# A decoder layer on one core: PE turns gated products before rows, the second sort is spread over 16 blocks, and ACT normalises most results

## The chip, the cores and the metric

The kernel runs on one core of a Trainium2 chip. The core has four compute engines with in-order queues of their own: PE (TensorE, matrix products and transposes), DVE (VectorE), ACT (ScalarE) and POOL (GpSimd). SP (SyncE) only issues DMAs here. The engines are ordered against each other by semaphores that the kernel waits for by hand. The metric is the device time of one execution in microseconds (us), the median of several runs.

## What is computed

The input is 64 sequences of 64 tokens with 128 features, 4096 tokens. The layer is a causal self-attention with 16 heads, a cross-attention with 16 heads of 64, and a mixture of experts, each with its residual and a layer norm behind it. The part that the change touches is the last one:

```python
gates = sigmoid(xf @ Wg)                       # 4096 x 8
vals, idx = top_k(gates, 2); vals = vals / vals.sum(-1)
shared = silu(xf @ Ws1) * (xf @ Ws3) @ Ws2     # one shared expert, 128 -> 256 -> 128
h = silu(xf @ We1[e]) * (xf @ We3[e])          # eight routed experts
routed = sum over the two chosen e of vals * (h @ We2[e])
out = (shared + routed) / 3
x = layernorm(x + out)
```

All of it is in float32. Only the two chosen experts of a token are computed: tokens are sorted by expert.

## The kernel before

The 4096 tokens are 32 tiles of 128 (`PAIRS`). They are sorted in two parts (`SPLIT`), of 18 and 14 tiles. A sort counts the tokens of each expert, gives every token two positions in a list in DRAM (`x_sorted`) that is cut into blocks of 128 rows, each of one expert, and POOL sends the rows there with indirect DMAs. The first part has 43 blocks and the second 35 (`BLOCKS`). SP loads them back in chunks (`CHUNKS`).

The expert stage is one loop over n from 0 to 109 (`N` = 110), here called step n. Steps 0 to 9 are the shared expert of tiles 0 to 9 (`FRONT`), steps 10 to 52 the blocks of the first part, 53 to 87 those of the second part, and 88 to 109 the shared expert of tiles 10 to 31. In a routed step the expert's number is read into a register, and the weights are addressed with it. In the others the address is fixed. In step n each engine does this, in this order:

- PE: `up(n)` (L1159 to L1161, three products 128x512 of split operands), the leftovers of the stage before in the first steps and, in step `RANKED`, the rank sums of the second sort (`drain`), `down(n-2)` (L1180, L1181), `rows_in(n+2)`, a transpose of the rows (L1148), and `turn_hidden(n-1)`, two transposes of the gated product (L1170). There is one PSUM bank each for the turned rows, the turned product and the result of `down`. `down(n-2)` waits until `ht(n-2)` is there and until DVE has taken the result of `down(n-3)`.
- ACT: `silu(n)` (L1619), leftovers, `x_high(n+2)`, the high half of the turned rows (L1613), and `hidden_in(n-1)`, the copy of the turned product to `ht` (L1625).
- DVE: `mul(n)`, the gated product (L1392), `take(n-2)`, the result of `down` out of PSUM (L1398 for a block, L1403 for a shared tile), and `x_low(n+2)`, the low half of the rows (L1385). Behind these it does whatever is listed for step n: a stage of the second sort (`sorting`, behind semaphore waits between all its instructions), `routed(t)`, the two additions of a token's weighted results (L1419), `z_statistics` (L1427), `z_variance` (L1431), and `x3(t)`, the final normalisation of a tile (L1453).
- POOL: once the second part's positions are there (`PLACED`), 28 indirect DMAs that send its rows (L561), then 36 that bring the first part's results back, and, once all second-part results are in DRAM, 28 that bring those back (`bring_back`, L1710).

The second sort runs in steps `RANKED` - 4 to `RANKED` + 2, which is 9 to 15. `exp_logits` on ACT, in step 9, feeds it; it needs another activation table, and `silu` needs its own again after it. Behind the loop the results are finished in four groups of tiles (`LAST`): 0 to 9, 10 to 22, 23 to 28 and 29 to 31. The first group's reciprocal root comes from POOL. For the others ACT loads the table of Sqrt after the last `hidden_in`, takes the root (L1679), and DVE refines its reciprocal (`z_root`, five dependent instructions, L1437 to L1446). All 32 `x3` are on DVE: tiles 0 to 9 in steps 90 to 99, the rest from step 112 on. SP stores each group when it is complete, and the program ends with the last store.

Of the kernel before, what the change touches and what calls it, by code (L numbers as in the profile page):

```python
# [402 lines left out]
PLACED = 29  # L403
# [79 lines left out]
def second_expert(nc, then, r, h):  # L483
    without_best(nc, then, r, h)
    largest_gate(nc, then, r, h, 1)
    first_of_largest(nc, then, r, h, 1)
# [51 lines left out]
def positions(nc, then, r, h):  # L538

    n = h["size"]  # L540
    then(nc.vector.tensor_tensor(h["rank"][:, :, :], h["rank"][:, :, :], over_keys(r["start"][:, :], n), ALU.add))
    for k, chosen in enumerate(("sel", "pick")):
        then(nc.vector.tensor_tensor(r["place"][:, 0:n, :], h[chosen][:, :, :], h["rank"][:, :, :].rearrange("p e t -> p t e"),
                                     ALU.mult))
        then(nc.vector.tensor_reduce(h["pos_f"][:, k, :], r["place"][:, 0:n, :], AX.X, ALU.add))
    then(nc.vector.tensor_copy(h["pos"][:, :, :], h["pos_f"][:, :, :]))  # L546
# [232 lines left out]
def lasting_memory(sb):  # L779
# [7 lines left out]
              "z_rstd": sb("ff_z_rstd", [P, PAIRS]), "z_check": sb("ff_z_check", [P, PAIRS]), "first_total": sb("ff_first_total", [P, D])})  # L787
# [10 lines left out]
def cross_and_experts(nc, sem, const, sa, pr, load_first, load_rest, m, fm, total, ps, ctx, cn, cn_in, act, mean, rstd, ident, wqk, wvu, bk, y_bias, power, eps, one, ff,  # L798
# [7 lines left out]
    gated, hidden, ht, z_stats, z_moments, z_rstd, z_check = (m[n] for n in (  # L806
        "gated", "hidden", "ht", "z_stats", "z_moments", "z_rstd", "z_check"))
# [9 lines left out]
                                     "var", "eps", "rstd", "root", "newton", "x3", "stored")}  # L817
# [9 lines left out]
    LAST = [range(0, FRONT), range(FRONT, 23), range(23, 29), range(29, 32)]  # L827
# [86 lines left out]
    with nc.Block() as block:  # L914

        @block.sync
        def _(sp):
# [53 lines left out]
            for ts in LAST:  # L971
                sp.wait_ge(f["x3"], ts.stop)
# [4 lines left out]
        def _(pe):  # L977
# [257 lines left out]
            for n in range(N + 2):  # L1235
# [5 lines left out]
                if n >= 2:  # L1241
                    down(n - 2, e[n - 2])
                if n + 2 < N:
                    rows_in(n + 2)
                if 1 <= n <= N:
                    turn_hidden(n - 1)

        @block.vector
        def _(dve):
# [84 lines left out]
            def body(i):  # L1334
# [33 lines left out]
                if i == FIRST_SORT:  # L1368
                    sort(0, second_expert, count_tokens)
                if i == FIRST_SORT + 1:  # L1370
                    sort(0, positions)
# [61 lines left out]
            def z_root(n):  # L1433
# [4 lines left out]
                dve.wait_ge(f["newton"], 4 * n - 3)  # L1438
# [433 lines left out]
```

## Time and profile before

| | us |
|---|---|
| median of 3 runs | 688.25 (687.84 to 688.41) |
| the profiled execution | 688.02 |
| its span, first to last instruction | 686.3 |
| PE's busy time | 640.5 |
| DVE's busy time | 542.9 |
| ACT's busy time | 414.7 |
| POOL's busy time | 314.9 |

The profile is one execution. Its span is 1.7 us shorter than its time. The granted clock of TensorE was 0.978 of full speed over the span. "PE" are products, "PEld" the weight loads ahead of them, each of which holds the next operand for one product or transpose. A timeline row is one instruction (or several in a row), with its start and its duration, and in brackets how long the engine had been idle before it and what ended that.

### The profile page before, as it was taken

What the parts mean: (1) busy time and instruction counts of PE and PEld (TensorE: products, weight loads), DVE (VectorE), ACT (ScalarE), POOL (GpSimd) and SP (SyncE); (2) the same over time, 40 slices, a digit from 0 to 9 for tenths busy, and PEclk for the clock granted to TensorE, in tenths of its full rate; (3) what the DMA queues carried; (4) which work ended last, traced back from release to release, by engine and by line L of the source; (5) the groups of instructions that cost most, each with busy time, mean ns of one, the idle gap of its engine ahead of it and who ended that gap; (6) DMA issues with size and microseconds to landing.
All of it is one profiled execution on the core that took longest, in us unless ns stands there. A gap on an engine that the chain in (4) does not pass through costs nothing.

```text
span 686.3 us, 25727 instructions
## 1 busy us (share of the span) xinstructions
PE 640.5 (93%) x10344; PEld 545.1 (79%) x10344; DVE 542.9 (79%) x1406; ACT 414.7 (60%) x978; POOL 314.9 (46%) x320
## 2 busy tenths in 40 slices
PE   6999999999899999999999999998979999999990
PEld 3777777778799999999999988997857777777870
DVE  7899999974698877887797999876585555787887
ACT  3677776652666666666666665666556555565650
POOL 4457666534443224332222214777317601774671
PEclk9999999997999999999999999999999999999995
DMA  8222121000400000000000000111513362333133
GB/s 264 85 64 64 47 64 53 4 2 26 109 11 26 25 26 25 26 3 10 11 10 11 10 11 18 36 33 37 156 42 91 101 165 55 84 84 89 52 93 100
DMA packets 52066, 38.10 MB, mean 56 GB/s; under 512 B 3952, under 2 KB 48496, under 8 KB 51952
## 3 DMA queue, kind: packets, MB, share of 16 engines
q1 hardware_dynamic: 47856, 28.07, 14.3%
q0 software_dynamic: 4096, 8.40, 4.2%
q8 instruction: 86, 1.41, 0.9%
q14 instruction: 28, 0.23, 0.1%
HBM read 19.94 MB, written 16.52 MB: 53 GB/s over the span
## 4 chain that ended last, share of the span: by engine, by line
PE 80%; DVE 15%; ACT 2%; issue 2%; ACTq 0%; POOL 0%; DVEq 0%; POOLq 0%
PE banks L1180 5%; PE banks L1029 5%; PE banks L1002 5%; PE banks L170 5%; PE banks L1003 4%; PE banks L1004 4%; PE banks L226 4%; PE banks L1039 3%; PE banks L1161 3%; PE banks L1050 3%; PE banks L1159 3%; PE banks L147 3%; PE banks L1160 3%; PE banks L1181 3%; PE banks L1170 3%; DVE ca_top L1276 3%
## 5 line engine op out<-in xcount | busy, mean ns | idle before, releaser
L1686 POOL TENSOR_TENSOR ca_prob<-ca_prob,ca_rsum 128x1024 f32<-128x1024 f32 x32 | 60.9, 1904 | 162.8 <-DVE ca_rsum L1288 162.8
L322 POOL TENSOR_TENSOR sa_prob<-sa_logit,sa_top 128x512 f32<-128x512 f32 x64 | 65.4, 1043 | 57.2 <-DVE sa_top L270 54.2
L1710 POOL DMA_INDIRECT ff_back<-y_sorted,rt_pos x64 | 61.1, 954 | 63.0 <-DMA y_sorted<-ff_rows 44.1
L1392 DVE TENSOR_TENSOR ff_hidden<-ff_gated,banks 128x256 f32<-128x256 f32 x110 | 46.2, 420 | 48.4 <-ACT ff_gated L1619 47.5
L561 POOL DMA_INDIRECT x_sorted<-act,rt_pos x64 | 62.1, 971 | 42.2 <-DVE rt_pos L546 24.0
L1002 PE MATMUL banks<-ca_t_hi,ca_wqk 128*128 128x256 f32 x256 | 78.1, 305 | 3.5 <-issue 2.0
L1003 PE MATMUL banks<-ca_t_hi,ca_wqk 128*128 128x256 f32 x256 | 73.4, 287 | 0.0
L1004 PE MATMUL banks<-ca_t_lo,ca_wqk 128*128 128x256 f32 x256 | 73.2, 286 | 0.0
L1180 PEld LDWEIGHTS banks<-w,ff_ht 128*128 128x128 f32 x220 | 32.8, 188 | 41.0 <-issue 32.6
L1556 ACT ACTIVATE ca_o<-banks 128x512 fp32r<-128x512 f32 x64 | 34.8, 595 | 50.6 <-PE banks L1050 50.6
L1619 ACT ACTIVATE ff_gated<-banks 128x256 f32<-128x256 f32 x110 | 42.2, 384 | 32.9 <-PE banks L1161 32.8
L1276 DVE TENSOR_REDUCE ca_top<-banks 128x8 f32<-128x512 f32 x64 | 41.0, 683 | 25.2 <-PE banks L1029 25.1
L1180 PE MATMUL banks<-w,ff_ht 128*128 (+1 forms) x220 | 51.8, 317 | 9.0 <-issue 3.5
L371 ACT ACTIVATE sa_pt<-banks 128x512 f32<-128x512 f32 x64 | 34.8, 595 | 39.6 <-PE banks L226 39.6
L1613 ACT ACTIVATE ca_t_hi<-banks 128x128 fp32r<-128x128 f32 x110 | 30.5, 277 | 40.1 <-PE banks L1148 40.0
L1002 PEld LDWEIGHTS banks<-ca_t_hi,ca_wqk 128*128 128x128 f32 x256 | 49.7, 194 | 6.2 <-issue 2.2
L1293 DVE TENSOR_TENSOR ca_o<-banks,ca_o 128x512 fp32r<-128x512 f32 x64 | 41.1, 684 | 15.7 <-ACT ca_o L1556 15.5
L1159 PE MATMUL banks<-w_hi,ca_t_hi 128*128 (+1 forms) x110 | 52.7, 479 | 0.0
L1269 DVE TENSOR_TENSOR ca_qk<-banks,bk 128x512 f32<-128x512 f32 x64 | 43.1, 674 | 8.9 <-PE banks L1004 7.5
L1003 PEld LDWEIGHTS banks<-ca_t_hi,ca_wqk 128*128 128x128 f32 x256 | 49.8, 195 | 0.0
L1004 PEld LDWEIGHTS banks<-ca_t_lo,ca_wqk 128*128 128x128 f32 x256 | 49.6, 194 | 0.0
L264 DVE TENSOR_TENSOR sa_logit<-banks,table 128x1024 f32<-128x1024 f32 x32 | 39.2, 1225 | 12.2 <-PE banks L147 12.2
(222 smaller groups left out, 1959.1 us busy)
## 6 DMA issues: line engine op xcount, KB each, us to landing
x_sorted<-zeros SPq DMA_DIRECT2D x9, 512.0 KB, 3.0
ff_rows<-x_sorted SPq DMA_DIRECT2D x8, 512.0 KB, 6.1
y_sorted<-ff_rows SPq DMA_DIRECT2D x8, 512.0 KB, 3.3
ca_cn<-in_ctx SPq DMA_DIRECT2D x16, 128.0 KB, 2.2
ca_w_raw<-in_L_ffn_We SPq DMA_DIRECT2D x16, 128.0 KB, 2.2
w<-in_L_ffn_We SPq DMA_DIRECT2D x2, 512.0 KB, 5.3
x_sorted<-act,rt_pos POOLq DMA_INDIRECT x64, 2.2
ff_back<-y_sorted,rt_pos POOLq DMA_INDIRECT x64, 2.6
```

The costliest lines, as they stand in the source:

```text
L322: nc.gpsimd.tensor_tensor(heads(prob[:, i % 2, part]), heads(logit[:, i % 2, part]), over_keys(top[:, i % 2, hs]), ALU.subtract).then_inc( ...
L561: nc.gpsimd.indirect_dma_start(h["x"], bass.IndirectOffsetOnAxis(h["pos"][:, k, at:at + 1], 0), act[:, t, :], None).then_inc(h["sent"], 16)
L1002: nc.tensor.matmul(to, hi[:, w], x_hi, start=True, stop=False)
L1003: nc.tensor.matmul(to, lo[:, w], x_hi, start=False, stop=False)
L1004: ins = nc.tensor.matmul(to, hi[:, w], x_lo, start=False, stop=True)
L1159: nc.tensor.matmul(u, x_hi, w_hi, start=True, stop=False)
L1180: nc.tensor.matmul(y, ht[:, n % 2, 0:P], w2[:, ds(e, 1), 0, :], start=True, stop=False)
L1269: nc.vector.tensor_tensor(k[:, 2 * n:2 * n + 2, :], bank("k", n)[:, :].rearrange("p (c t) -> p c t", c=2), over_keys(bk[:, 2 * n:2 * n + 2 ...
L1276: nc.vector.tensor_reduce(top[:, p, 8 * side:8 * side + 8], heads(ps_s[side][:, :]), AX.X, ALU.max).then_inc(s["top"], 1)
L1392: nc.vector.tensor_tensor(hidden[:, n % 2, :], gated[:, n % 2, :], ps_u[n % 2][:, FF:2 * FF], ALU.mult).then_inc(f["mul"], 1)
L1686: nc.gpsimd.tensor_tensor(heads(prob[:, p, :]), heads(prob[:, p, :]), over_keys(rsum[:, p, :]), ALU.mult).then_inc(s["norm"], 1)
L1710: nc.gpsimd.indirect_dma_start(back[half][:, kth, t, :], None, h["y"], bass.IndirectOffsetOnAxis(h["pos"][:, kth, t:t + 1], 0)).then_inc(h ...
```

## The change

Four things change.

1. In a step, PE does `turn_hidden(n-1)` before `rows_in(n+2)`, and ACT does `hidden_in(n-1)` before `x_high(n+2)`.
2. The second sort is cut into more stages, `RANKED` is 18 instead of 13, and the stages lie in steps 10, 12, 13, 15 to 18, 20, 21, 23 and 25. The gates' weights are computed after the positions, so that `PLACED` of this part is 25 instead of 29 instructions. `exp_logits` stays in step 9. The first sort has the same instructions in the same order.
3. The final normalisation goes to ACT as an Identity with scale and bias for 24 tiles, and stays on DVE for eight (20 to 25, 29 and 31). The bias is a new vector, minus mean times reciprocal root (`shift`, one DVE instruction for each group). Tiles 0 to 9 are done on ACT in steps 90, 92 and so on to 108.
4. The groups are 0 to 9, 10 to 25, 26 to 29 and 30, 31. The table of Sqrt is loaded right behind `silu(109)`, ahead of `hidden_in(108)`, instead of after `hidden_in(109)`.

```diff
@@ sorting, second part
-            sorting = {RANKED - 4: (best_gate, best_expert), RANKED - 3: (second_expert,), RANKED - 2: (count_tokens,),
-                       RANKED - 1: (own_rank, gate_values), RANKED: (expert_blocks,), RANKED + 1: (positions,), RANKED + 2: (block_experts,)}
+            sorting = {RANKED - 8: (best_gate,), RANKED - 6: (best_expert,), RANKED - 5: (second_gate,), RANKED - 3: (second_expert,),
+                       RANKED - 2: (count_tokens,), RANKED - 1: (own_rank,), RANKED: (expert_blocks,), RANKED + 2: (first_positions,),
+                       RANKED + 3: (second_positions,), RANKED + 5: (gate_values,), RANKED + 7: (block_experts,)}
-PLACED = 29
+PLACED = (29, 25)
-RANKED = 13
+RANKED = 18
@@ the last groups
-    LAST = [range(0, FRONT), range(FRONT, 23), range(23, 29), range(29, 32)]
+    LAST = [range(0, FRONT), range(FRONT, 26), range(26, 30), range(30, 32)]
+    BY_DVE = [(), tuple(range(20, 26)), (29,), (31,)]
+    BY_ACT = [tuple(u for u in ts if u not in BY_DVE[g]) for g, ts in enumerate(LAST)]
-    X3_AT = [FRONT + ROUTED + 2 + t for t in range(FRONT)] + [N + 2 + t // 3 for t in range(13)]
-    X3_AT += [N + 7] * 3 + [N + 8] * 3 + [N + 10] * 3
+    SHIFT_AT = ROUTED + FRONT + 1
+    X3_AT = [SHIFT_AT + 1 + 2 * u for u in range(FRONT)]
+    ROOT_AT = [N + 2, N + 7, N + 11]
+    X3_DVE_AT = {N + 3: (20, 21), N + 4: (22,), N + 5: (23, 24), N + 6: (25,), N + 7: (29,), N + 11: (31,)}
@@ PE, in step n
                     down(n - 2, e[n - 2])
+                if 1 <= n <= N:
+                    turn_hidden(n - 1)
                 if n + 2 < N:
                     rows_in(n + 2)
-                if 1 <= n <= N:
-                    turn_hidden(n - 1)
@@ DVE
+                nc.vector.tensor_tensor(root, root, check, ALU.mult).then_inc(f["newton"], 1)
+                dve.wait_ge(f["newton"], 5 * n)
+                shift(n)
+            def shift(n):
+                ts = slice(LAST[n].start, LAST[n].stop)
+                nc.vector.scalar_tensor_tensor(out=z_shift[:, ts], in0=z_moments[:, ts, 0], scalar=-1.0, in1=z_rstd[:, ts],
+                                               op0=ALU.mult, op1=ALU.mult).then_inc(f["shift"], 1)
@@ ACT
+            def x3(u):
+                actv.wait_ge(f["shift"], [u in ts for ts in LAST].index(True) + 1)
+                nc.scalar.activation(total[:, u, :], summed(u), ACT.Identity, bias=z_shift[:, u:u + 1],
+                                     scale=z_rstd[:, u:u + 1]).then_inc(f["x3"], 1)
             for n in range(N + 1):
                 if n < N:
                     silu(n)
+                if n == N - 1:
+                    actv.preload_act_table(ACT.Sqrt)
                 drain(n)
+                if n >= 1:
+                    hidden_in(n - 1)
                 if n + 2 < N:
                     x_high(n + 2)
-                if n >= 1:
-                    hidden_in(n - 1)
-            actv.preload_act_table(ACT.Sqrt)
-            for ts in LAST[1:]:
-                actv.wait_ge(f["var"], ts.stop)
-                nc.scalar.activation(z_rstd[:, ts.start:ts.stop], z_moments[:, ts.start:ts.stop, 1], ACT.Sqrt,
-                                     bias=eps[:, 0:1]).then_inc(f["root"], 1)
+                if n in X3_AT:
+                    x3(X3_AT.index(n))
+            for g, ts in enumerate(LAST):
+                if g:
+                    actv.wait_ge(f["var"], ts.stop)
+                    nc.scalar.activation(z_rstd[:, ts.start:ts.stop], z_moments[:, ts.start:ts.stop, 1], ACT.Sqrt,
+                                         bias=eps[:, 0:1]).then_inc(f["root"], 1)
+                    for u in BY_ACT[g]:
+                        x3(u)
```

## Rows read from the trace of the kernel before

**Rows 1.** The page: busy time, share of the span, instructions of each engine
```profile
PE 640.5 (93%) x10344; PEld 545.1 (79%) x10344; DVE 542.9 (79%) x1406; ACT 414.7 (60%) x978; POOL 314.9 (46%) x320
```

**Rows 2.** L1159, once a step: count, ns min/median/max, first and last start, stretch by stretch
```profile
L1159 PE MATMUL banks<-w_hi,ca_t_hi x18: 474/478/482, 496.6 to 529.7; 128*128 x18
...
L1159 PE MATMUL banks<-w_hi,ca_t_hi x34: 474/477/482, 529.7 to 585.2; 128*128 x34
...
L1159 PE MATMUL banks<-w_hi,ca_t_hi x29: 474/477/483, 586.9 to 633.5; 128*128 x27, 128*128 128x512 f32 x2
...
L1159 PE MATMUL banks<-w_hi,ca_t_hi x8: 474/476/483, 635.1 to 645.7; 128*128 128x512 f32 x8
...
L1159 PE MATMUL banks<-w_hi,ca_t_hi x12: 474/477/483, 647.2 to 665.0; 128*128 128x512 f32 x12
```

**Rows 3.** The timeline of a plain routed step (start, us, engine, line)
```profile
542.33 0.30 PEld L1180 LDWEIGHTS banks<-w,ff_ht 128*128 128x128 f32 x2 [0.29 <-issue]
...
542.88 0.27 PE L1148 MATMUL banks<-ident,ff_rows 128*128 128x128 f32 x1
...
542.99 0.38 PE L1170 MATMUL banks<-ident,ff_hidden 128*128 128x128 f32 x2
...
543.10 0.19 PEld L1159 LDWEIGHTS banks<-w_hi,ca_t_hi 128*128 128x128 f32 x1
...
543.19 0.28 ACT L1613 ACTIVATE ca_t_hi<-banks 128x128 fp32r<-128x128 f32 x1 [0.29 <-PE banks L1148]
...
543.41 0.38 ACT L1625 ACTIVATE ff_ht<-banks 128x256 f32<-128x256 f32 x1
...
543.50 0.29 DVE L1385 TENSOR_TENSOR ca_t_lo<-banks,ca_t_hi 128x128 fp32r<-128x128 f32 x1
...
543.93 0.30 PEld L1180 LDWEIGHTS banks<-w,ff_ht 128*128 128x128 f32 x2 [0.29 <-issue]
...
544.11 0.38 ACT L1619 ACTIVATE ff_gated<-banks 128x256 f32<-128x256 f32 x1 [0.32 <-PE banks L1161]
...
544.53 0.42 DVE L1392 TENSOR_TENSOR ff_hidden<-ff_gated,banks 128x256 f32<-128x256 f32 x1 [0.73 <-ACT ff_gated L1619]
...
544.87 0.28 DVE L1398 COPY ff_rows<-banks 128x128 f32<-128x128 f32 x1
```

**Rows 4.** The timeline in the second sort: a late take and the load behind it
```profile
508.87 0.28 DVE L1398 COPY x_first<-banks 128x128 f32<-128x128 f32 x1
...
509.39 0.30 PEld L1180 LDWEIGHTS banks<-w,ff_ht 128*128 128x128 f32 x2 [0.83 <-issue]
```

**Rows 5.** The timeline of DVE: the stage of step 13, and the product behind it
```profile
507.10 0.17 DVE L522 COPY rt_ranks<-banks 128x16 f32<-128x16 f32 x1
...
508.53 0.42 DVE L1392 TENSOR_TENSOR ff_hidden<-ff_gated,banks 128x256 f32<-128x256 f32 x1
```

**Rows 6.** The timeline of DVE: the additions of a tile, up to the product behind
```profile
597.52 0.73 DVE L1419 SCALAR_TENSOR_TENSOR ff_total<-ff_back,rt_weight,ff_total 128x128 f32<-128x128 f32 x2
...
598.37 0.40 DVE L1392 TENSOR_TENSOR ff_hidden<-ff_gated,banks 128x256 f32<-128x256 f32 x1
```

**Rows 7.** The timeline of ACT: the load of a table
```profile
498.08 1.28 ACT L1619 ACT_TABLE_LOAD   x1
```

**Rows 8.** The end: DVE's groups by line from 660 us, then the timeline
```profile
L1453 DVE SCALAR_TENSOR_TENSOR ff_total<-ff_total,ff_z_moments,ff_z_rstd 128x128 f32<-128x128 f32 x22 | 6.4, 343 | 0.1
...
669.31 0.29 DVE L1403 SCALAR_TENSOR_TENSOR ff_total<-banks,act 128x128 f32<-128x128 f32 x1 [0.91 <-PE banks L1181]
...
679.49 0.73 DVE L1419 SCALAR_TENSOR_TENSOR ff_total<-ff_back,rt_weight,ff_total 128x128 f32<-128x128 f32 x2
...
683.77 0.37 SPq L973 DMA_DIRECT2D out<-ff_total  x1
```

**Rows 9.** The page's DMA issues (us to landing), and POOL's last one
```profile
ff_back<-y_sorted,rt_pos POOLq DMA_INDIRECT x64, 2.6
...
672.09 0.96 POOL L1710 DMA_INDIRECT ff_back<-y_sorted,rt_pos  x1 [0.30 <-issue]
```

More of the change, by code:

```diff
@@ L480, in best_expert, with second_gate, second_expert @@
     first_of_largest(nc, then, r, h, 0)
-def second_expert(nc, then, r, h):
+def second_gate(nc, then, r, h):
     without_best(nc, then, r, h)
     largest_gate(nc, then, r, h, 1)
+def second_expert(nc, then, r, h):
     first_of_largest(nc, then, r, h, 1)
@@ L535, in expert_blocks, with ranks_in_blocks, place, first_positions @@
                                         op0=ALU.mult, op1=ALU.add))
-def positions(nc, then, r, h):
+def ranks_in_blocks(nc, then, r, h):
+    then(nc.vector.tensor_tensor(h["rank"][:, :, :], h["rank"][:, :, :], over_keys(r["start"][:, :], h["size"]), ALU.add))
+def place(nc, then, r, h, k):
     n = h["size"]
[L541 to L545, printed above, removed]
+    then(nc.vector.tensor_tensor(r["place"][:, 0:n, :], h["pick" if k else "sel"][:, :, :],
+                                 h["rank"][:, :, :].rearrange("p e t -> p t e"), ALU.mult))
+    then(nc.vector.tensor_reduce(h["pos_f"][:, k, :], r["place"][:, 0:n, :], AX.X, ALU.add))
+def first_positions(nc, then, r, h):
+    ranks_in_blocks(nc, then, r, h)
+    place(nc, then, r, h, 0)
+def second_positions(nc, then, r, h):
+    place(nc, then, r, h, 1)
     then(nc.vector.tensor_copy(h["pos"][:, :, :], h["pos_f"][:, :, :]))
@@ L805, in cross_and_experts @@
         "v", "prob", "pt", "o_hilo", "t_hi", "t_lo", "top", "rsum", "yt", "x2t", "y_stats", "moments", "y_rstd", "w_raw"))
-    gated, hidden, ht, z_stats, z_moments, z_rstd, z_check = (m[n] for n in (
-        "gated", "hidden", "ht", "z_stats", "z_moments", "z_rstd", "z_check"))
+    gated, hidden, ht, z_stats, z_moments, z_rstd, z_check, z_shift = (m[n] for n in (
+        "gated", "hidden", "ht", "z_stats", "z_moments", "z_rstd", "z_check", "z_shift"))
     back = fm["back"]
@@ L816, in cross_and_experts @@
     f = {n: sem("ff_" + n) for n in ("up", "silu", "mul", "h_ps", "ht", "down", "y", "xt_ps", "hi", "lo", "part", "sum", "st",
-                                     "var", "eps", "rstd", "root", "newton", "x3", "stored")}
+                                     "var", "eps", "rstd", "root", "newton", "shift", "x3", "x3_dve", "stored")}
     x_in = [[sem(f"ff_x_in{n}_{c}") for c in range(len(CHUNKS[n]))] for n in range(2)]
@@ L970, in _ @@
                 keep(1, c)
-            for ts in LAST:
-                sp.wait_ge(f["x3"], ts.stop)
+            for g, ts in enumerate(LAST):
+                sp.wait_ge(f["x3"], sum(len(us) for us in BY_ACT[:g + 1]))
+                if BY_DVE[g]:
+                    sp.wait_ge(f["x3_dve"], sum(len(us) for us in BY_DVE[:g + 1]))
                 sp.dma_start(out[:, ts.start:ts.stop, :], total[:, ts.start:ts.stop, :]).then_inc(f["stored"], 16)
@@ L1368, in body @@
                 if i == FIRST_SORT:
-                    sort(0, second_expert, count_tokens)
+                    sort(0, second_gate, second_expert, count_tokens)
                 if i == FIRST_SORT + 1:
-                    sort(0, positions)
+                    sort(0, first_positions, second_positions)
                 softmax_in(i, 0)
@@ L1503, in _ @@
             x_low(1)
-            for n in range(max(X3_AT) + 1):
+            for n in range(ROOT_AT[-1] + 1):
                 if n < N:
@@ L1515, in _ @@
                 if n in sorting:
-                    if n == RANKED - 4:
+                    if n == RANKED - 8:
                         dve.wait_ge(halves[1]["l_exp"], 1)
@@ L1526, in _ @@
                         z_statistics(u)
-                for u in range(PAIRS):
-                    if X3_AT[u] == n:
-                        x3(u)
+                if n == SHIFT_AT:
+                    dve.wait_ge(f["rstd"], 1)
+                    shift(0)
+                if n in ROOT_AT:
+                    z_root(ROOT_AT.index(n) + 1)
+                for u in X3_DVE_AT.get(n, ()):
+                    x3(u)
         @block.scalar
@@ L1642, in drain @@
                     output(last, late_bank("y", last))
-                if n == RANKED - 4:
+                if n == RANKED - 9:
                     exp_logits(halves[1])
```

24 lines of the change are left out of this document (11 added, 13 removed).

## The prediction

> **What bounds the kernel now.** I read the page first: PE is busy for 93% of the span, DVE for 79% and ACT for 60% [rows 1]. That doesn't say what one step of the expert stage waits for, so the next view is the one line that occurs once in a step, stretch by stretch [rows 2]. The 34 steps 27 to 60 take 57.2 us, 1.68 each, the 29 steps 61 to 89 take 48.2, the eight steps 90 to 97 take 12.1, 1.51 each, and the 11 from 98 take 17.8. The 17 steps 10 to 26, with the second sort, take 33.1, 1.95 each. A plain step between them takes 1.60: the load L1180 starts at 542.33 and again at 543.93 [rows 3]. The excess over 1.60 in steps 27 to 89 is mostly short stalls that the profile puts down to PE's own issue; I keep them.
>
> Three loops run through a step [rows 3]. I count from the start of L1180's load.
>
> Loop 1, the product. L1170 starts 0.66 later, ACT's copy to ht 0.42 after that and lasts 0.38, and the next L1180 load starts 0.14 after its end: 0.66 + 0.42 + 0.38 + 0.14 = 1.60. That is the whole step, so this loop binds, though the row's bracket says "issue".
>
> Loop 2, the result bank. From L1180 to L1159 0.77, from there to silu 1.01, silu and the gap behind it 0.42, the product 0.34 until take starts, take 0.28. From a late take's end to the load is 0.24 (509.15 to 509.39) [rows 4]. Sum 3.06, for two steps, so a step can't be under 1.53 by this one.
>
> Loop 3, the rows. L1385, the low half, starts 1.17 after L1180. DVE then does its extra work X of that step, then the product and take for the next. With 0.21 for the low half (0.29 less the 0.08 by which DVE's instructions overlap), 0.34, 0.28 and 0.24, two steps take at least 1.17 + 1.07 + X = 2.24 + X. At 1.60 a step, X is free up to 0.96.
>
> Behind the loop DVE binds: from take(109) at 669.31 to the last store it works nearly without a gap, and 22 normalisations there are 6.4 us of it [rows 8].
>
> **The swap on PE and ACT.** L1170 starts 0.11 earlier, as L1148 (0.11 before it, 542.88 to 542.99) is now behind it. Loop 1 becomes 1.49. Loop 2 is unchanged and binds at 1.53. The cover that ends is loop 3's: x_high now queues on ACT behind the copy to ht. L1170 starts at 0.55, the copy at 0.97, x_high 0.32 later at 1.29, the low half at 1.60 instead of 1.17. Two steps now take 2.67 + X, and at 3.06 for two steps X is free only up to 0.39. Queued behind x_high are the next silu and, through DVE, take and PE's `down`.
>
> Steps 27 to 60 have no X: 34 times 0.065 is 2.1 us gained. If PE's own issue already takes 1.60 the gain is 0, if loop 2 is looser than rows 4 say it is up to 34 times 0.11, 3.7. I take 2.1, as rows 4 are of the same two instructions.
>
> Steps 61 to 89: 18 of the 29 carry two additions, X = 0.73, or 0.85 where statistics follow them [rows 6]. Pairs then need 3.40 to 3.52. With no step under 1.49, walking the 18 places one after the other gives 48.3 us, or 1.66 a step. Before, the plain steps are 46.4 and 1.8 are the other stalls [rows 2], of which I let half hide under the new ones: 48.3 + 0.9 = 49.2, against 48.2, a loss of 1.0 (between a loss of 2.8, nothing hidden and every pair late, and a gain of 1.5 if loop 3 isn't as tight as counted).
>
> Steps 90 to 97: fixed addresses make a step 0.09 shorter [rows 2]. Loop 2 gives 1.48, ACT's normalisation in every second step 0.02 more: 0.1 gained. Steps 98 to 104 have X of 0.95 (additions, statistics, a variance): 2.58 + 0.95 is 3.53 for two, 12.4 for seven; the other four at 1.5, and 0.2 for ACT: 18.6 against 17.8, a loss of 0.8. Taking three normalisations from DVE here frees nothing that binds.
>
> **The sort.** The stage of step 13 takes 1.43 (507.10 to 508.53), seven instructions with the copy ahead of them [rows 5], about 0.25 each when chained. Its eleven new stages have two to seven of them, 0.3 to 1.4 us. Before, with X free up to 0.96 but lumps up to 2.5 us in one step and no free step between, they made the 17 steps 5.9 us longer than 27.2. After, all but one of the stages are over 0.39, so nearly each costs, but by less: walking the pairs I get 4.3 us. With 17 times 1.53 = 26.0, about 2.0 for leftovers and ACT's two table loads of 1.28 [rows 7], which stay, and 0.5 of issue stall: 32.8 against 33.1, a gain of 0.3 (bounds: a loss of 1.0, a gain of 3). The positions come in step 21, not 14, some 11 us later. POOL then has 28 sends; it waited over 30 us for the first part's results afterwards. SP issues the second part's first load only after them, at about 560, and step 51 reads it at 570: it is covered by some 3 us.
>
> **The end.** Fourteen normalisations leave DVE: 14 times 0.27 (6.4 / 22, less overlap) is 3.8 us. Three shifts of 0.2 come in, 0.6. The trace of before shows no such activation on ACT from SBUF with pointers for scale and bias. It costs between 0.28, a copy of 128x128, and 0.38, one of twice the width [rows 3], and each pointer may add to it; I take 0.38 apart. Ten of them stand between the first shift and the second root, so the root is about 0.35 late for DVE. The Sqrt table load of 1.28 now stands ahead of hidden_in(108): this copy ends 1.0 later, and take(109) with it, on which DVE waits. 3.8 - 0.6 - 0.35 - 0.95 = 1.9 us gained. POOL doesn't decide: its last DMA is issued at 672.09 and lands 2.6 later [rows 9], while DVE gets to that tile at 679.49 [rows 8].
>
> **Two rules of the Trainium skill.** The rows price a table load at 1.28 and show silu directly behind it [rows 7]. The Trainium skill (ScalarE: Activation LUTs, What ACT_TABLE_LOAD costs) adds a drain of about 1.38 us to a switch, and gives an activation with two pointers about 0.48 us for 128 elements, of which 0.09 overlap. The trace doesn't show the drain. By that rule the end would gain 1.4 us less.
>
> The rows show VectorE at 0.34 for one normalisation [rows 8]. The Trainium skill (ScalarE: Activation LUTs, Rules for kernel authors) says to leave multiplications and additions to VectorE. It speaks against the move, which pays only because DVE has a queue there and ACT none.
>
> **Sum.** 0.3 + 2.1 - 1.0 + 0.1 - 0.8 + 1.9 = 2.6 us. The profiled execution is 688.0, so 685.4; the median stands 0.2 above it: 685.6.
>
> **Rivals.** A, loop 3 and loop 2 have more slack than counted, and the step falls to 1.49 all through: 3.7 in steps 27 to 60, 1.5 in 61 to 89, 1.5 in the sort, 1.9 at the end, 8.6 us: 680. For it speaks that the steps with additions show no delay now; against it, that rows 4's 0.24 is measured. Chance 0.20.
>
> The rows show that a load can start while the product before it runs (L1159's at 543.10 while L1170 lasts until 543.37) [rows 3]. The Trainium skill (TensorE: Matmul & The Clock Gate) says that PE pulls weight loads ahead of running products; with `ht` early enough L1180's load would hide too. It is a way in which A could come about.
>
> B, slower: the late low half. If PE's issue of the register-addressed loads holds the plain step at 1.60, the swap gains nothing there, while each DVE extra still meets 2.67 + X. X is then free up to 0.53, and the losses are 2.4 in steps 61 to 89, 1.0 in the sort, 0.8 in 98 to 104, less 1.9 at the end: 2.3 us slower, 690.5. It decides from the point where loop 1 gives less than about 0.03 a step. For it: the bracket says "issue" for every one of these loads. Chance 0.18.
>
> C, the end doesn't shorten: the chain from ACT's ten normalisations to the second root, or the table load, costs as much as DVE saves. 688.25 - 0.7 = 687.5. Chance 0.18.
>
> **How the numbers follow.** The forecast has 0.44, with a range of its own of 684.0 to 687.5. A measurement can tell 0.2%, 1.4 us, from no change, so the border of faster is 686.9. Of the forecast 0.33 lies below it and 0.11 within; A is faster; of C 0.04 is faster and 0.14 within; B is slower. Faster 0.57, same 0.25, slower 0.18. The range reaches half into A and half into B: 681.0 to 690.2.
>
> **What would show it.** Right: plain steps of 1.53 to 1.54 in 30 to 60; L1385 1.6 after L1180; in steps 61 to 89 an alternation of about 1.5 and 1.9; the sort's steps 10 to 26 near 32.8 us in all; ht of step 108 1.3 late; routed(31) about 1.5 to 2 us earlier, and 5.9 us from its start to the end of the span. Wrong: plain steps of 1.60 (B) or under 1.50 (A), steps with additions as short as the others, or a second root that waits for ACT by over 1 us.

## The result, and the profile after

| | before | after |
|---|---|---|
| median | 688.24 us (687.84 to 688.41) | 684.47 us (683.71 to 684.76) |
| ratio | | 0.995, 95% interval 0.9937 to 0.9962 |
| span of the profiled execution | 686.3 us | 683.0 us |

The change makes the kernel 3.8 us faster, 0.5% of its time; 685.6 was predicted, 2.6 us faster. The busy times answer to [rows 1]: DVE lost 3.8 us of work, ACT gained 3.3, PE's is the same. From the page of after:

```profile
PE 640.5 (94%) x10344; PEld 545.9 (80%) x10344; DVE 539.1 (79%) x1386; ACT 418.0 (61%) x1002; POOL 314.9 (46%) x320
```

The first product of a step, now L1182, answers to [rows 2], with the same columns. The first of the 18 is step 10, the last step 27:

```profile
L1182 PE MATMUL banks<-w_hi,ca_t_hi x18: 476/477/487, 496.5 to 528.6; 128*128 x18
...
L1182 PE MATMUL banks<-w_hi,ca_t_hi x34: 475/478/487, 528.6 to 583.5; 128*128 x34
...
L1182 PE MATMUL banks<-w_hi,ca_t_hi x29: 474/477/487, 585.2 to 631.7; 128*128 x27, 128*128 128x512 f32 x2
...
L1182 PE MATMUL banks<-w_hi,ca_t_hi x8: 475/481/482, 633.4 to 644.0; 128*128 128x512 f32 x8
...
L1182 PE MATMUL banks<-w_hi,ca_t_hi x12: 475/478/482, 645.5 to 663.4; 128*128 128x512 f32 x12
```

A stretch is taken from the start of its first step to the start of the next stretch's first step (to a hundredth). All sums are of spans:

| steps | before | after | gained | predicted |
|---|---|---|---|---|
| up to 9 | | | 0.1 | 0 |
| 10 to 26 | 33.17 | 32.16 | 1.0 | 0.3 |
| 27 to 60 | 57.13 | 56.52 | 0.6 | 2.1 |
| 61 to 89 | 48.25 | 48.29 | 0.0 | -1.0 |
| 90 to 97 | 12.11 | 12.06 | 0.05 | 0.1 |
| 98 to 108 | 17.79 | 17.89 | -0.1 | -0.8 |
| 109 to the end | 21.26 | 19.62 | 1.6 | 1.9 |

The sum of the column is 3.3, the difference of the spans of the two profiled executions; the medians are 3.8 apart. So the total came out near the forecast while two of its terms, the plain steps and the steps with additions, were wrong with opposite signs. That is luck.

A stretch's time is from one profiled execution. How far it can vary shows in swap_only and undo_sort below, which do the same work in steps 10 to 26: 33.60 and 34.24.

A plain step of after, from its timeline; it answers to [rows 3]:

```profile
549.83 0.30 PEld L1203 LDWEIGHTS banks<-w,ff_ht 128*128 128x128 f32 x2 [0.29 <-issue]
...
550.76 0.28 DVE L1421 COPY ff_rows<-banks 128x128 f32<-128x128 f32 x1
550.79 0.38 ACT L1657 ACTIVATE ff_ht<-banks 128x256 f32<-128x256 f32 x1 [0.40 <-PE banks L1193]
...
550.95 0.19 PEld L1184 LDWEIGHTS banks<-w_hi,ca_t_lo 128*128 128x128 f32 x1
...
551.38 0.29 DVE L1408 TENSOR_TENSOR ca_t_lo<-banks,ca_t_hi 128x128 fp32r<-128x128 f32 x1 [0.33 <-ACT ca_t_hi L1645]
551.46 0.30 PEld L1203 LDWEIGHTS banks<-w,ff_ht 128*128 128x128 f32 x2 [0.32 <-issue]
```

The low half, L1408, starts 1.55 behind L1203's load, as the 1.60 of the prediction had it. But the copy to `ht` is over at 551.17 and take at 551.04, and the load that needs both comes only at 551.46. Neither loop 1 nor loop 2 is what it waits for.

Step 27 isn't a plain step in after. The sort's last stage is listed for step 25 and takes until 529.17 on DVE, and `take` is late behind it:

```profile
528.51 0.45 DVE L571 TENSOR_REDUCE rt_expert<-rt_taken 128x35 f32<-128x280 f32 x1
...
529.54 0.28 DVE L1421 COPY ff_rows<-banks 128x128 f32<-128x128 f32 x1
...
530.07 0.30 PEld L1203 LDWEIGHTS banks<-w,ff_ht 128*128 128x128 f32 x2 [0.93 <-issue]
```

Step 27 takes 2.23 instead of 1.60. The 33 steps 28 to 60 take 54.29 instead of 55.54, and their median hardly moves, 1.60 to 1.59.

DVE's waits in 615 to 668 us of after (total us, times, longest) show the price of the swap:

```profile
DVE ca_t_lo L1408 <- ACT ca_t_hi L1645: 5.4, 18, 0.5
DVE ff_hidden L1415 <- ACT ff_gated L1651: 2.6, 9, 0.4
```

Before, DVE never waited for the high half there, and for silu it waited 6.6 us:

```profile
DVE ff_hidden L1392 <- ACT ff_gated L1619: 6.6, 16, 0.7
```

The end, from the timeline of after; it answers to [rows 8]:

```profile
664.78 1.28 ACT L1709 ACT_TABLE_LOAD   x1
666.08 0.38 ACT L1657 ACTIVATE ff_ht<-banks 128x256 f32<-128x256 f32 x1
...
668.67 0.29 DVE L1426 SCALAR_TENSOR_TENSOR ff_total<-banks,act 128x128 f32<-128x128 f32 x1 [0.91 <-PE banks L1204]
...
671.78 3.96 ACT L1661 ACTIVATE ff_total<-ff_total,ff_z_shift,ff_z_rstd 128x128 f32<-128x128 f32 x10 [3.71 <-DVE ff_z_shift L1475]
...
675.96 0.18 DVE L1460 RECIPROCAL ff_z_rstd<-ff_z_rstd 128x4 f32<-128x4 f32 x1 [0.55 <-ACT ff_z_rstd L1720]
...
677.43 0.73 DVE L1442 SCALAR_TENSOR_TENSOR ff_total<-ff_back,rt_weight,ff_total 128x128 f32<-128x128 f32 x2
...
680.78 0.37 SPq L996 DMA_DIRECT2D out<-ff_total  x1
```

The ten normalisations on ACT take 3.96 us, and DVE waits 0.55 for the root behind them (0.35 predicted). `routed(31)` starts at 677.43, 2.06 earlier than before, and 5.57 from the end of the span (5.9 predicted).

### The profile page after: what moved, and what is told of

Same layout as the page of the kernel before. It is cut to its first block, busy times and chain, and to the rows that moved or that the text cites. A ratio compares the mean times of both kernels' runs of the same rounds, so it can differ in the third digit from the quotient of the medians.

```text
span 683.0 us, 25734 instructions
## 1 busy us (share of the span) xinstructions
PE 640.5 (94%) x10344; PEld 545.9 (80%) x10344; DVE 539.1 (79%) x1386; ACT 418.0 (61%) x1002; POOL 314.9 (46%) x320
## 4 chain that ended last, share of the span: by engine, by line
PE 81%; DVE 13%; ACT 3%; issue 2%; ACTq 0%; POOL 0%; DVEq 0%; POOLq 0%
PE banks L1203 5%; PE banks L1052 5%; PE banks L1025 5%; PE banks L170 5%; PE banks L1026 4%; PE banks L1027 4%; PE banks L226 4%; PE banks L1062 4%; PE banks L147 3%; PE banks L1204 3%; PE banks L1184 3%; PE banks L1182 3%; PE banks L1183 3%; PE banks L1193 3%; DVE ca_top L1299 3%; PE banks L1073 3%
## 5 line engine op out<-in xcount | busy, mean ns | idle before, releaser
L1657 ACT ACTIVATE ff_ht<-banks 128x256 f32<-128x256 f32 x110 | 42.3, 385 | 50.4 <-PE banks L1193 50.1
L1203 PEld LDWEIGHTS banks<-w,ff_ht 128*128 128x128 f32 x220 | 33.2, 188 | 39.8 <-issue 29.8
L1203 PE MATMUL banks<-w,ff_ht 128*128 (+1 forms) x220 | 49.9, 308 | 8.6 <-ACT ff_ht L1657 2.1
L1408 DVE TENSOR_TENSOR ca_t_lo<-banks,ca_t_hi 128x128 fp32r<-128x128 f32 x110 | 31.9, 290 | 30.5 <-ACT ca_t_hi L1645 29.6
L1182 PE MATMUL banks<-w_hi,ca_t_hi 128*128 (+1 forms) x110 | 53.0, 481 | 0.0
```

The costliest lines, as they stand in the source:

```text
L1182: nc.tensor.matmul(u, x_hi, w_hi, start=True, stop=False)
L1203: nc.tensor.matmul(y, ht[:, n % 2, 0:P], w2[:, ds(e, 1), 0, :], start=True, stop=False)
```

## The experiments

Each is given with its ratio to the kernel before, run on the same chip, and with its stretches as above. Between runs on different chips the ratios are compared, not the medians.

| | ratio (interval) | 10-26 | 27-60 | 61-89 | 98-108 | 109 on | span |
|---|---|---|---|---|---|---|---|
| before | 1 | 33.17 | 57.13 | 48.25 | 17.79 | 21.26 | 686.3 |
| after | 0.995 (0.9937 to 0.9962) | 32.16 | 56.52 | 48.29 | 17.89 | 19.62 | 683.0 |
| undo_swap | 0.9943 (0.9924 to 0.9962) | 30.69 | 57.06 | 48.37 | 17.22 | 19.59 | 681.2 |
| undo_sort | 0.999 (0.9976 to 1.0004) | 34.23 | 56.63 | 48.81 | 17.88 | 19.65 | 685.4 |
| end_only | 0.9979 (0.9964 to 0.9994) | 33.20 | 57.19 | 48.22 | 17.81 | 19.84 | 685.2 |
| swap_only | 1.003 (1.0018 to 1.0042) | 33.60 | 56.62 | 48.73 | 18.44 | 21.71 | 687.8 |
| fixed_after | one run | 31.29 | 50.72 | 45.84 | 17.88 | 19.76 | 675.8 |
| fixed_unswapped | one run | 29.49 | 51.90 | 44.01 | 17.19 | 19.65 | 671.4 |
| read_only | one run | 31.28 | 51.86 | 45.81 | 17.88 | 19.70 | 674.7 |
| late_read | 1.0101 (1.0084 to 1.0119) | 33.47 | 61.63 | 51.01 | 17.92 | 19.61 | 692.9 |
| two_banks | 0.9914 (0.9894 to 0.9933) | 31.64 | 56.91 | 46.44 | 16.83 | 19.85 | 679.7 |
| two_banks_unswapped | 0.9922 (0.9908 to 0.9935) | 30.69 | 56.99 | 48.09 | 16.82 | 19.60 | 680.8 |
| two_banks_sqrt_last | 0.9902 (0.9886 to 0.9917) | 31.72 | 56.77 | 46.44 | 16.81 | 19.85 | 680.0 |
| mid_read | 1.0211 (1.019 to 1.0232) | 35.14 | 66.97 | 54.32 | 17.57 | 20.33 | 702.2 |

### The parts alone

**undo_swap**: the change without the swap.

```diff
-                if 1 <= n <= N:
-                    turn_hidden(n - 1)
                 if n + 2 < N:
                     rows_in(n + 2)
+                if 1 <= n <= N:
+                    turn_hidden(n - 1)
...
-                if n >= 1:
-                    hidden_in(n - 1)
                 if n + 2 < N:
                     x_high(n + 2)
+                if n >= 1:
+                    hidden_in(n - 1)
```

> The changed kernel with the swap alone undone: PE turns the rows before the gated product again, and ACT does x_high before the copy to ht. The sort's new stages and the new end stay. My theory (three loops, two steps take 2.24 + X with the old order and 2.67 + X with the new): plain steps 27 to 60 go back to 1.60, 57.1 us instead of 56.5; the sort's stages, all but two below the free 0.96, cost almost nothing: the 17 steps 10 to 26 take 30 to 31 us instead of 32.2; steps 61 to 89 stay at 48.2; steps 98 to 108 at 17.5 to 17.9. Sum: 0.5 to 1.5 us faster than the changed kernel, so 683.0 to 684.0. Rival (the swap is what the change gains in the steps): slower than the changed kernel by 1 to 2 us, 685.5 to 686.5, with steps 10 to 26 no shorter than 32.

**undo_sort**: the change with the old places and groups of the sort's stages.

```diff
-            sorting = {RANKED - 8: (best_gate,), RANKED - 6: (best_expert,), RANKED - 5: (second_gate,), RANKED - 3: (second_expert,),
-                       RANKED - 2: (count_tokens,), RANKED - 1: (own_rank,), RANKED: (expert_blocks,), RANKED + 2: (first_positions,),
-                       RANKED + 3: (second_positions,), RANKED + 5: (gate_values,), RANKED + 7: (block_experts,)}
+            sorting = {RANKED - 4: (best_gate, best_expert), RANKED - 3: (second_gate, second_expert), RANKED - 2: (count_tokens,),
+                       RANKED - 1: (own_rank, gate_values), RANKED: (expert_blocks,), RANKED + 1: (first_positions, second_positions),
+                       RANKED + 2: (block_experts,)}
...
-RANKED = 18
+RANKED = 13
```

> The changed kernel with the sort's stages back in steps 9 to 15. Swap and end stay. My theory: with X free only up to 0.39 the lumps of 0.8 to 2.5 us cost more than they did with the old order: steps 10 to 26 take 34 to 35 us instead of 32.2, and the whole is 1.5 to 3 us slower than the changed kernel, 686 to 687.5. Rival (the dealing out brings nothing, because the DVE work of the sort is the same in sum): within 0.7 us of the changed kernel.

**end_only**: both undone, so that only the normalisation on ACT, the new groups and the early table load are left.

> The kernel before with the new end alone: groups, normalisations on ACT, shift, table load behind silu(109). Order of PE and ACT and the sort's stages as before. My theory: 1.7 us gained behind step 109 and nothing elsewhere, 686.3 to 686.8. Rival (taking the first ten normalisations from DVE in steps 90 to 99 shortens those steps, 1.81 and 1.90 us at most before): 1 us more, 685.3 to 685.8.

**swap_only**: the kernel before with the swap.

```diff
-                if n + 2 < N:
-                    rows_in(n + 2)
                 if 1 <= n <= N:
                     turn_hidden(n - 1)
+                if n + 2 < N:
+                    rows_in(n + 2)
...
-                if n + 2 < N:
-                    x_high(n + 2)
                 if n >= 1:
                     hidden_in(n - 1)
+                if n + 2 < N:
+                    x_high(n + 2)
```

> The kernel before with the swap alone. My theory: 0.6 us gained in steps 27 to 60, 0 to 1 lost in steps 61 to 89, 1 to 2 lost in the sort's steps 9 to 18, 0 to 0.8 lost in steps 98 to 108, where DVE has the normalisations too: 0.5 to 3 us slower than before, 688.7 to 691. Rival (the swap shortens the steps by itself): 0.6 to 3 us faster than before.

The first product's rows of undo_swap, steps 10 to 26 and 27 to 60:

```profile
L1182 PE MATMUL banks<-w_hi,ca_t_hi x17: 476/478/482, 496.2 to 525.3; 128*128 x17
...
L1182 PE MATMUL banks<-w_hi,ca_t_hi x34: 475/478/487, 526.9 to 582.2; 128*128 x34
```

Step 27 starts at 526.9, against 528.6 in after. Three things follow.

The swap alone makes the kernel slower, by 0.3% and clear of 1. Inside the change it isn't worth its place either: without it the ratio is 0.9943, whose interval overlaps that of after, and the span of the one profiled execution is 1.8 shorter. By stretch, undo_swap against after, the swap gains 0.5 in steps 27 to 60 and costs 1.5 in the sort and 0.7 in steps 98 to 108. With the sort's old places it costs less there, 0.4 (before to swap_only, where 1 to 2 was expected) or 1.0 (end_only to undo_sort).

The sort's new places are the largest part. From end_only to undo_swap the 17 steps go from 33.20 to 30.69, 2.5 gained; with the swap, from undo_sort to after, 2.1. The late low half takes 1.5 of this back.

The end gains 1.4 to 1.6 from step 109 on (21.26 to 19.84, 21.26 to 19.62).

### What holds the plain step

The row of after left 0.29 between `ht` and the load. Two suspects were in the text: the result bank, and PE's own issue.

**fixed_after**: the expert's number is not read, and is a constant of the block's number. So the routed results are computed with other weights than the reference's; the work is the same.

```diff
-                return pe.value_load(halves[half]["expert"][0:1, b:b + 1], min_val=0, max_val=E)
+                return b % E
```

> The changed kernel with the expert of a block fixed in the program (block number modulo 8), so that PE reads no register and computes no address. The products use other weights than the reference; the work is the same in size. Theory 'issue': in the changed kernel PE's own issue holds the plain steps at 1.49 to 1.65 us; without it they become 1.47 to 1.48, as steps 93 to 99 are, and the 34 steps 27 to 60 take about 50.5 us instead of 56.5. Theory 'data' (loop 2, take, is what holds them): 1.53 to 1.55 remain, 52.5 us or more.

**fixed_unswapped**: the same on undo_swap, with the same weights left out.

> The changed kernel with the swap undone and the experts fixed (no read, no address arithmetic, other weights than the reference). Loop 1 with a fixed address is 1.51 us, as the steps 91 to 99 of the kernel before show, so steps 27 to 60 take 51.4 us, 0.7 more than with the swap; steps 61 to 89, with X now free only up to 0.9, about 44.5, at least 1 us less than the 45.8 with the swap.

**read_only**: the number is read, and the constant is used; other weights again.

```diff
-                return pe.value_load(halves[half]["expert"][0:1, b:b + 1], min_val=0, max_val=E)
+                pe.value_load(halves[half]["expert"][0:1, b:b + 1], min_val=0, max_val=E)
+                return b % E
```

> The changed kernel in which PE reads the expert number of each block but does not use it; the weights' addresses are fixed (block number modulo 8), so the products use other weights than the reference. With neither, steps 27 to 60 took 50.7 us, with both 56.5. If the read is what costs: 54 us or more. If the address arithmetic is: 52 or less.

The 34 steps fall from 56.52 to 50.72. Step 27 still takes 2.2, and the other 33 take 1.46 to 1.49 each, without a stall. The timeline of fixed_after:

```profile
550.98 0.38 ACT L1657 ACTIVATE ff_ht<-banks 128x256 f32<-128x256 f32 x1 [0.28 <-PE banks L1193]
...
551.12 0.19 PEld L1184 LDWEIGHTS banks<-w_hi,ca_t_lo 128*128 128x128 f32 x1
...
551.47 0.31 PEld L1203 LDWEIGHTS banks<-w,ff_ht 128*128 128x128 f32 x2 [0.16 <-ACT ff_ht L1657]
```

The bracket names `ht`, and the load follows it by 0.11. But a load that only `ht` holds follows it closer, as in fixed_unswapped, where the gap is 0.05:

```profile
542.41 0.39 ACT L1657 ACTIVATE ff_ht<-banks 128x256 f32<-128x256 f32 x1
...
542.85 0.30 PEld L1203 LDWEIGHTS banks<-w,ff_ht 128*128 128x128 f32 x2 [0.21 <-ACT ff_ht L1657]
```

So loop 1 with a fixed address is 0.66 + 0.42 + 0.38 + 0.05 = 1.51 in the old order, the step of fixed_unswapped, and would be 1.40 in the new. What holds fixed_after at 1.47 is something else. Its load stands 0.12 behind the end of take in 33 of 34 steps, and loop 2 with this 0.12 in place of 0.24 is 2.94 for two steps, 1.47. The products themselves also come every 1.47, in steps 93 to 97 of two_banks (below), where take holds nothing. These two aren't told apart by a run.

What holds the load in the other kernels is seen in PE's sequencer, the part of the engine that does the waits, the reads and the address arithmetic. Its rows (count, ns min/median/max) for the read of the number in the plain steps, first of before:

```profile
L1137 PEldq TENSOR_LOAD <-rt_expert x34: 296/302/945, 531.2 to 586.7; - x34
L1137 PEldq FUSED_REGOPS  x33: 151/151/151, 532.2 to 585.6; - x33
L1137 PEldq SEQ_ASSERT  x33: 18/18/18, 532.4 to 585.8; - x33
```

The same of after, with the arithmetic of the load itself as the last row:

```profile
L1160 PEldq TENSOR_LOAD <-rt_expert x33: 296/302/922, 530.7 to 583.5; - x33
L1160 PEldq FUSED_REGOPS  x33: 151/151/151, 531.4 to 583.9; - x33
L1160 PEldq SEQ_ASSERT  x33: 18/18/18, 531.6 to 584.1; - x33
...
L1203 PEldq FUSED_REGOPS  x34: 46/46/46, 530.0 to 584.3; - x34
```

From one load of `down` to the next the sequencer of a register-addressed step does, in a row, two waits and three pieces of arithmetic, for the second load of `down` and for the next `up` (0.62 or more), the read (0.30), and then arithmetic and an assertion on the number, the wait for take, and the arithmetic of the next `down` with its wait for `ht` (0.545 or more, in every kernel with registers and the read in this place). That is 1.47 if no wait holds it, hardly less than the step.

In before it is loop 1 that binds, as predicted. In 21 of the 33 steps 28 to 60 the load follows `ht` by 0.13; the arithmetic of the load starts 0.04 behind the end of the copy to `ht`, and the wait instruction ahead of it was done up to 0.13 sooner than needed. The 0.14 of loop 1 is this arithmetic with the 0.05 of a fixed address. In after only two of 33 loads follow `ht` so closely. In 21 of the 33 the load comes 0.54 to 0.56 behind the end of the read (in 6 of 33 before), so neither `ht` nor take delays it: the read is late.

And the read is late because of the low half. The transpose of the rows and the next `up` both wait for it in PE's queue, ahead of the read. In before the sequencer reaches the next wait instruction, the one of L1176, 0.41 or more after the low half is done; in after it does so within 0.05 in 16 of 33 steps. One of them, in the timeline and in the sequencer:

```profile
554.66 0.29 DVE L1408 TENSOR_TENSOR ca_t_lo<-banks,ca_t_hi 128x128 fp32r<-128x128 f32 x1 [0.38 <-ACT ca_t_hi L1645]
```

```profile
L1176 PEldq EVENT_SEMAPHORE  x1: 51/51/51, 555.0 to 555.0; - x1
```

The low half starts 1.55 behind a load of `down` and lasts 0.29. From its end to the read it is then 0.39 at least, the read takes 0.30, and the load follows 0.545 behind it. My estimate from these is 3.08 for two steps, 1.54 a step, without any extra work on DVE. This is a path of loop 3 that the prediction doesn't have: the late low half reaches `down` through PE's own queue. No run removes this wait alone. For it speaks that two_banks, which takes the path through take away, doesn't shorten the plain steps, and that fixed_after and read_only, which shorten the sequencer's part, bring them to 1.47.

The stalls that the prediction kept are the same read: it takes up to 0.92 in after and 0.95 in before. In before the seven reads above 0.9 lie eight steps apart (they make 28, 36, 44, 52 and 64, 72, 80 long); why isn't shown. One stall of after, the read and the load behind it (each is one instruction, the row gives its duration three times):

```profile
L1160 PEldq TENSOR_LOAD <-rt_expert x1: 922/922/922, 543.6 to 543.6; - x1
...
L1203 PEldq FUSED_REGOPS  x1: 46/46/46, 545.0 to 545.0; - x1
L1203 PEld LDWEIGHTS banks<-w,ff_ht x1: 186/186/186, 545.1 to 545.1; 128*128 128x128 f32 x1
```

Of the 5.8 us that fixed_after gains in steps 27 to 60, the read accounts for 1.1 (read_only, 51.86, with most steps at 1.47 and a few of 1.6 to 1.8). The other 4.7 go with the address from the register. In read_only the read has the same 0.30 and the same arithmetic on the number behind it, but four pieces of arithmetic are gone, those of the addresses (L1203, L1204, L1182 and L1183 in after). Each takes a turn of about 0.1 in the sequencer: from the load to the read it is 0.30 at the least instead of 0.62, and from the read's end to the load 0.41 instead of 0.545. So the sequencer needs 1.01 instead of 1.47, and is ahead of the products.

**late_read**: the read at the end of PE's step, behind `rows_in`, to take it out of the way of `down`.

```diff
                     up(n, e[n])
-                if n + 1 < N:
-                    e[n + 1] = expert(n + 1)
...
                     rows_in(n + 2)
+                if n + 1 < N:
+                    e[n + 1] = expert(n + 1)
```

> The changed kernel with the read of the next block's expert number into PE's register moved from between up(n) and down(n-2) to the end of the step, behind the transposes. If the read holds up the load of down, steps 27 to 60 shorten from 56.5 to 53 to 55 us and the whole by 2 to 5 us. If it is the address arithmetic behind the waits, nothing changes, within 0.7 us; moved to a place ahead of the first product it could also cost as much there as it saves.

**mid_read**: the read between `down` and `turn_hidden`, on two_banks (below), with the same lines moved.

> The kernel with two result banks, with the read of the next block's expert number moved from ahead of down(n-2) to right behind it, ahead of the transposes, where PE has 0.66 us of passes and transposes queued. If the time is that of the read itself and nothing queued covers it where it stands, plain steps shorten from 1.49 to 1.65 to about 1.50, 2 to 3 us in steps 27 to 60. If it only moves what waits for it (the transposes now instead of down), no change or, as at the end of the step, a loss of several us.

In late_read the hoped-for gain missed, and in mid_read the rival came true, with a larger loss than it named: 5.1 and 10.1 us more in the 34 steps than without the move. In late_read they take 61.63, and its timeline shows where the wait went:

```profile
549.21 0.19 PEld L1182 LDWEIGHTS banks<-w_hi,ca_t_hi 128*128 128x128 f32 x1 [0.55 <-issue]
...
549.54 0.19 PEld L1184 LDWEIGHTS banks<-w_hi,ca_t_lo 128*128 128x128 f32 x1
...
549.77 0.42 PEld L1203 LDWEIGHTS banks<-w,ff_ht 128*128 128x128 f32 x2
```

The load of `down` comes 0.23 behind the third of `up`. The first load of `up`, whose address now waits for the read just ahead of it, stands idle 0.55. In mid_read a plain step mostly takes 1.87 to 2.0. The old place was the best of the three. There the read starts at 550.58, before the first load of the next `up` at 550.60, so that it runs while the products of `up` do; that this is the reason isn't shown by a run of its own.

### The result bank

**two_banks**: `down` writes into two banks in turn from n = 20 on, which PE does in step 22, and waits for the take before the last.

```diff
+    TWO_FROM = 20
+
+    def result_bank(n):
+        return ring[0] if n >= TWO_FROM and n % 2 == 0 else ps_z
...
-                    pe.wait_ge(f["y"], n)
+                    pe.wait_ge(f["y"], n - 1 if n >= TWO_FROM else n)
...
-                y = ps_z[:, 0:D].unsqueeze(1)
+                y = result_bank(n)[:, 0:D].unsqueeze(1)
```

> The changed kernel with a second PSUM bank for the result of down from step 22 on (blocks 20, 22 and so on), so that down(n) waits for take(n-2) instead of take(n-1). By my loops this takes loop 2 and the return of loop 3 away: steps 61 to 89 from 48.3 to 46 or less, steps 98 to 108 from 17.9 to about 17.2 (DVE's own sum then binds), steps 27 to 60 by up to 1 us. In all 2 to 4 us faster than the changed kernel. Rival (the steps with additions are bound by DVE's sum or by PE's issue, not by the late low half): within 0.7 us of the changed kernel.

**two_banks_unswapped**: the same on undo_swap.

> The same second bank in the changed kernel with the swap undone. Loop 1 binds there at 1.60, and X was free up to 0.96 already: within 0.7 us of the same kernel with one bank (683.1 beside a before of 687.4), steps 61 to 89 within 0.5 us of 48.4. Rival (waits for take cost in every order): 1 to 2 us faster.

In steps 27 to 60 the second bank gives nothing, 56.91 against 56.52. So loop 2, which the prediction let bind at 1.53, does not bind there. In steps with additions it gives 1.85 with the swap (48.29 to 46.44) and 0.3 without it (48.37 to 48.09), and in steps 98 to 108 it gives 1.1 and 0.4: there the late low half had delayed take, and through the one bank `down`. This is the kernel in which the swap pays in steps 61 to 89, 48.09 to 46.44, while it still costs 0.95 in steps 10 to 26. two_banks is faster than after, 0.9933 at most against 0.9937 at least; the two orders with two banks can't be told apart. For two_banks_unswapped no more than 0.7 us was expected of the second bank; by the ratios it is 1.4, by the spans 0.4, so that this isn't settled.

### The early table load

**two_banks_sqrt_last**: two_banks, with the table of Sqrt loaded behind the loop as before.

```diff
-                if n == N - 1:
-                    actv.preload_act_table(ACT.Sqrt)
...
                     x3(X3_AT.index(n))
+            actv.preload_act_table(ACT.Sqrt)
```

> The kernel with two result banks, with the load of the Sqrt table back behind the last copy to ht. By my sum the early load costs 0.95 us of DVE's waiting for the last two results of down, and saves nothing, as DVE needs the first root only 2 us after them: the stretch from the start of step 109 to the end of the span shortens from 19.8 to about 18.9, the whole to about 680.0. Rival (the first root comes later and DVE waits for it): within 0.3 us of the kernel with the early load.

The stretch from step 109 stays, 19.85 in both. From two_banks' timeline:

```profile
660.84 0.38 ACT L1656 ACTIVATE ff_gated<-banks 128x256 f32<-128x256 f32 x1
...
665.12 0.29 DVE L1431 SCALAR_TENSOR_TENSOR ff_total<-banks,act 128x128 f32<-128x128 f32 x1 [0.91 <-PE banks L1209]
```

And from that of two_banks_sqrt_last, with POOL's issue for tile 29:

```profile
661.10 0.38 ACT L1656 ACTIVATE ff_gated<-banks 128x256 f32<-128x256 f32 x1
...
663.52 0.96 POOL L1757 DMA_INDIRECT ff_back<-y_sorted,rt_pos  x1 [0.30 <-issue]
...
664.39 0.29 DVE L1431 SCALAR_TENSOR_TENSOR ff_total<-banks,act 128x128 f32<-128x128 f32 x1 [0.91 <-PE banks L1209]
...
666.38 0.74 DVE L1447 SCALAR_TENSOR_TENSOR ff_total<-ff_back,rt_weight,ff_total 128x128 f32<-128x128 f32 x2 [0.96 <-DMA ff_back<-y_sorted,rt_pos]
```

From silu(109) to take(109) it is 4.28 with the early load and 3.29 without, 0.99 less, as the prediction's 0.95. But then DVE waits 0.96 for a DMA. `routed(28)` waits for a semaphore that tile 28 shares with tile 29, and the last of its four DMAs is issued at 663.52 and lands 2.86 later. POOL has 28 of these to issue, one each 1.26 us, and no faster step before makes them come sooner. In after the same DMA is issued at 665.13, and `routed(28)` starts at 669.63, so there is some 1.6 us of room in it; that late load was not tried on after itself. two_banks has used the room up, and it and two_banks_sqrt_last are the fastest two, equal within their intervals.

## Why the prediction was right, point by point

In its total it was right, 2.6 predicted, 3.8 measured, but in part by luck: the terms that were too high (1.5 in steps 27 to 60) and too low (1.0 in 61 to 89, 0.7 in the sort, 0.65 in 90 to 108) cancel for the most part.

**Steps 27 to 60, 2.1 predicted, 0.6 measured: the step that failed.** Loop 1 at 1.60 was right for before, against the bracket that says "issue". What failed is that with loop 1 at 1.49 the next bound is loop 2 at 1.53. Two things were left out. The late low half was counted only where DVE has extra work, through take; it also holds PE's own queue, whose waits, read and arithmetic need 1.47 by themselves, and the plain step stays at 1.59 in the median. And "steps 27 to 60 have no X" leaves out the sort's last stage, which costs 0.63 in step 27.

**Steps 61 to 89, a loss of 1.0 predicted, none measured.** The late low half is there: DVE's waits for the high half are new, and the steps run from 1.49 to 2.04 where they were 1.59 to 2.12. The walk of 48.3 is what was measured, 48.29; to the hundredth that is luck, as such a walk gives 48.1 with X of 0.73 in every place and 48.8 with 0.85 wherever statistics follow. What was wrong is the 0.9 on top. By this count the long reads hide wholly under DVE's delays, not by half; no run shows that by itself. With no reads in the way, fixed_after against fixed_unswapped, the swap costs 1.8 in this stretch (45.84 against 44.01).

**The sort, 0.3 predicted, 1.0 measured.** The 32.8 was close to 32.16. But 0.63 of the gain comes back as a loss in step 27, so that the sort's stages with the swap gain 0.4. The sort's own gain, 2.5, and the swap's cost there, 1.5, were inside one sum, so that the text nowhere says that the two parts work against each other. That is the more useful reading of this change.

**Steps 90 to 108, 0.7 lost predicted, 0.05 lost measured.** The swap does cost 0.7 in steps 98 to 108 (17.22 to 17.89). The other parts gave 0.6 back, from 17.79 to 17.22, which the prediction had at nothing ("frees nothing that binds"): steps 100 and 101, where DVE had no gap, go from 1.81 and 1.90 to 1.54 and 1.63 without their normalisations. end_only has 17.81 with a wait of 0.76 for one of POOL's DMAs in it; with the new sort that wait is gone.

**The end, 1.9 predicted, 1.6 measured.** The terms hold where they can be seen: the table load 0.99 (0.95), the wait for the second root 0.55 (0.35), 5.57 behind `routed(31)` (5.9). The rows price an activation with two pointers, which before didn't show, at 0.48 apart and at 0.39 in a row (3.96 for ten, less 0.48, over nine). The figures of the Trainium skill (ScalarE: Activation LUTs, What ACT_TABLE_LOAD costs) come to an estimate of 0.48 for it with an overlap of 0.09, and the trace agrees with both. The skill's drain of 1.38 at a switch isn't in the trace: the load ends at 666.06, and the copy behind it starts at 666.08. Its rule that would have taken 1.4 from the end does not hold here.

**The rivals.** A, 1.49 all through, doesn't occur with registers; with fixed addresses the steps without extra work are at 1.47, those with additions are not. There the load of `down` starts while the last product of `up` runs, as the Trainium skill (TensorE: Matmul & The Clock Gate, Step-by-step: what each phase is for) has it, and the trace agrees (551.47, L1184's product lasting from 551.35 to 551.75). B comes nearest in the plain steps: the low half is late, and the register-addressed queue takes most of the gain away. But its premise, that PE's issue holds the step of before, is wrong; it holds it only after the swap. And the loss that it names occurs only without the other parts, 0.3% in swap_only. Its -2.4 for steps 61 to 89 was too large; the loss there was 0.5 in swap_only and none in after. C did not come: the chain through ACT costs DVE a wait of 0.55, and the table load 0.99, of the 3.8 saved.

## What to carry to other kernels

When a load waits and the profile says "issue", look at the sequencer's own rows, and at when each of its instructions could have started. A dependency that adds up to the step can be the true one, as here before the change, and a queue that is only 0.13 shorter takes over as soon as it is relieved. A swap that shortens one chain lengthens another by the same instruction. What that costs is to be followed through every wait on what comes later, those in another engine's queue too. Split a bundle by parts even when the sum is good: this one holds a part that is worth 2.5 us and one that gives 1.5 of them back.

## What was not expected of the hardware

Addresses from a register cost PE 4.7 us over 34 steps with five such operands each, 0.14 a step. The arithmetic is short, 0.03 to 0.05 each, but each piece takes a turn of about 0.1 in the sequencer, which is in line with the waits. The read of one number from SBUF by PE's queue takes 0.30, but up to 0.92 in the longest of 33, and five of 32 plain steps of after are stretched by it to more than 0.7 between the last load of `up` and the first of `down`. And moving that read by a few instructions, to where the queue seemed free, made the steps 0.15 and 0.3 longer.
